# Mixing, routing, scattering and the experts' tables in one stage of four batches, with the bias added two tiles ahead and the square root first on ScalarE

## What was changed

The bias goes to the projection: GpSimd adds it to each x tile two tiles ahead and stores the sum in memory, and the mixing loads that sum in place of x. `combine`, `route` and the beginning of `experts` become `combine_and_route`, without loops: the tiles are done in batches of 16, 14, 12 and 8. One tile after a batch has been mixed VectorE routes it and GpSimd scatters it. Input tiles have three buffers in place of two. ScalarE writes both copies of a normalised row straight into the rows to be sent, and in each tile takes the square root before the rest of its work. A scan replaces the log-step prefix sums. The table of blocks and the fillers follow the last batch in the same stage.

```diff
@@ project_and_mix, sync and gpsimd
             def load(i, b):
                 sp.wait_ge(xn_ok[b], i)
+                sp.wait_ge(biased[b], i)
...
+            def add_bias(i, b):
+                pool.wait_ge(x_in[b], 16 * i + 16)
+                pool.wait_ge(xb_stored[b], 16 * i)
+                pool.tensor_tensor(xb[:, b, :], xt[:, b, :], bias[:, :], ALU.add).then_inc(biased[b], 1)
+                pool.wait_ge(biased[b], i + 1)
+                hold(pool)
+                pool.dma_start(xb_d[ds((2 * i + b) * P, P), :], xb[:, b, :]).then_inc(xb_stored[b], 16)
...
                 for b in range(2):
                     t = 2 * i + b
+                    if exists(i, b, 2):
+                        add_bias(i + 1, b)
                     pool.wait_ge(xT_ok[b], i + 1)
@@ combine and route become combine_and_route
+    E, B = EXPERTS, 3
+    BATCHES = ((0, 16), (16, 30), (30, 42), (42, NT))
...
+        def batch_due(t):
+            for k, (t0, t1) in enumerate(BATCHES):
+                if min(t1 + 1, NT - 1) == t:
+                    return k
@@ sync
+            for t in range(NT):
+                load(t)
+                for t0, t1 in BATCHES:
+                    if t == t1 + B:
+                        begin_output(t0, t1)
+            begin_output(*BATCHES[-1])
+            sp.wait_ge(table_ok, 1)
...
@@ gpsimd
-                    pool.tensor_tensor(xb[:, b, :], xt[:, b, :], bias[:, :], ALU.add).then_inc(biased[b], 1)
...
+            for k, (t0, t1) in enumerate(BATCHES):
+                pool.wait_ge(slots_ok, 3 * k + 3)
+                for c in range(2):
+                    pool.wait_ge(copied[c], t1)
+                hold(pool)
+                for t in range(t0, t1):
+                    for c in range(2):
+                        pool.indirect_dma_start(sent_d, bass.IndirectOffsetOnAxis(slot_i[:, t, c:c + 1], 0), rows[:, t, c, :], None,
+                                                bounds_check=E * CAP - 1, oob_is_err=False).then_inc(sent, 16)
@@ vector
-                    dve.tensor_scalar(xn[:, b, :], x2_t, mv[:, b, 0:1], rs[:, b:b + 1], ALU.subtract, ALU.mult).then_inc(xn_ok[b], 1)
...
+                dve.wait_ge(rs_ok, t + 1)
+                dve.scalar_tensor_tensor(shift[:, b:b + 1], mv[:, b, 0:1], -1.0, rs[:, b:b + 1], ALU.mult, ALU.mult).then_inc(shift_ok, 1)
+                k = batch_due(t)
+                if k is not None:
+                    route(k)
...
+            dve.wait_ge(counted_all, 1)
+            then(dve.tensor_tensor(counts[:, :], p_total[:, 0:E], region[:, :], ALU.add))
+            dve.tensor_copy(fill_i[:, :], counts[0:1, :]).then_inc(table_ok, 1)
@@ vector, route(k)
+                dve.tensor_tensor_scan(so_far[k][:, :, :].rearrange("p e t -> p (e t)"), resets[k][:, :, :].rearrange("p e t -> p (e t)"),
+                                       taken[k][:, :, :].rearrange("p e t -> p (e t)"), 0.0, ALU.mult, ALU.add).then_inc(chosen_ok, 1)
@@ scalar
+            def normalise(t, c):
+                b = t % 2
+                return act.activation(rows[:, t, c, 0:DIM], x2[:, t, :], ACT.Identity, bias=shift[:, b:b + 1], scale=rs[:, b:b + 1]).then_inc(copied[c], 1)
...
+            for t in range(NT):
+                deviation(t)
+                if t >= 1:
+                    normalise(t - 1, 1)
+                    keep_turned(t - 1)
+                if t >= 2:
+                    keep_logits(t - 2)
+                act.wait_ge(shift_ok, t + 1)
+                normalise(t, 0)
...
+                k = batch_due(t)
+                if k is not None:
+                    act.wait_ge(exponents_in, k + 1)
+                    w = BATCHES[k][1] - BATCHES[k][0]
+                    act.activation(equal[:, 0:w, :], work[:, 0:w, :], ACT.Exp).then_inc(exponents, 1)
@@ tensor
+                if k is not None:
+                    w = BATCHES[k][1] - BATCHES[k][0]
+                    pe.wait_ge(chosen_ok, k + 1)
+                    pe.matmul(p_rank[:, 0:w * E], ones[:, :], so_far[k][:, :, 0:w], start=True, stop=False)
+                    pe.matmul(p_rank[:, 0:w * E], upper[:, :], taken[k][:, :, 1:w + 1], start=False, stop=True).then_inc(ranked, 1)
```

More of the change, by code:

```diff
@@ L1188, in combine @@
[L1188 to L1204, removed]
-        block = ctx.enter_context(nc.Block())
-        @block.sync
[L1209 to L1235, removed]
-                    pool.tensor_tensor(xb[:, b, :], xt[:, b, :], bias[:, :], ALU.add).then_inc(biased[b], 1)
[L1238 to L1283, removed]
-                    dve.wait_ge(sd_ok[b], i + 1)
-                    dve.reciprocal(rs[:, b:b + 1], sd[:, b:b + 1]).then_inc(rs_ok[b], 1)
-                    if more:
-                        add_graph_part(*following)
-                    dve.wait_ge(rs_ok[b], i + 1)
-                    dve.wait_ge(turned[b], i)
-                    dve.wait_ge(kept[b], i)
-                    dve.tensor_scalar(xn[:, b, :], x2_t, mv[:, b, 0:1], rs[:, b:b + 1], ALU.subtract, ALU.mult).then_inc(xn_ok[b], 1)
@@ L1349, in route @@
-def route(nc, xn, x2, logits, sent_d, counts, out):
-    E, RB, W = EXPERTS, 5, 8
-    whole = NODES // (W * P)
-    pieces = [(W * j, W, P) for j in range(whole)]
-    pieces += [(r // P, 1, min(P, NODES - r)) for r in range(whole * W * P, NODES, P)]
-    with ExitStack() as ctx:
-        sb, ps, sem, sems, hold = tools(nc, ctx, "route")
-        out_begun = sem("out_begun")
+        xb, ag, xT = sb("xb", [P, B, DIM]), sb("agg", [P, B, AGG]), sb("xT", [P, B, KC * P])
+        rw = sb("rw", [P, KC, E])
@@ L1369, in route @@
-        before = [sb("before0", wide), sb("before1", wide)]
-        rows, slot_now = sb("rows", [P, RB, 2, SENT]), sb("slot_now", [P, RB, 2], I32)
-        p_rank, p_total = ps("rank"), ps("total")
-        counted, tri, own, exponents_in, exponents, chosen_ok, ranked, slots_ok, counts_ok = (
-            sem(n) for n in ("counted", "tri", "own", "exponents_in", "exponents", "chosen", "ranked", "slots_ok", "counts_ok"))
-        rows_ok, sent = sems("rows", RB), sems("sent", RB)
-        def over_experts(a):
-            return a.rearrange("p (t o) -> p t o", o=1).to_broadcast([P, NT, E])
@@ L1379, in over_nodes @@
-        def over_nodes(a):
-            return a.rearrange("p (o e) -> p o e", o=1).to_broadcast([P, NT, E])
+        prob, work, equal, index = (sb(n, [P, MOST, E]) for n in ("prob", "work", "equal", "index"))
+        chosen = sb("chosen", [P, 2, MOST, E])
+        most, total, first = sb("most", [P, MOST]), sb("total", [P, MOST]), sb("first", [P, MOST])
+        top, slot, slot_i = sb("top", [P, 2, MOST]), sb("slot", [P, MOST, 2]), sb("slot_i", [P, NT, 2], I32)
+        taken = [sb(f"taken{k}", [P, E, t1 - t0 + 1]) for k, (t0, t1) in enumerate(BATCHES)]
@@ new lines, in combine_and_route @@
+        so_far = [sb(f"so_far{k}", [P, E, t1 - t0 + 1]) for k, (t0, t1) in enumerate(BATCHES)]
+        resets = [sb(f"resets{k}", [P, E, t1 - t0 + 1]) for k, (t0, t1) in enumerate(BATCHES)]
+        TB, J, ENTRIES = BLK // P, NP // BLK, NBLK + 2
+        counts = sb("counts", [P, E])
+        filler = sb("filler", [P, TB, SENT])
+        cap_i, cap_f, cnt, step_i, step_f = sb("cap_i", [1, E], I32), sb("cap_f", [1, E]), sb("cnt", [1, E]), sb("step_i", [1, J], I32), sb("step_f", [1, J])
+        filled, nblk, ends = sb("filled", [1, E, J]), sb("nblk", [1, E]), sb("ends", [1, E])
@@ new lines, in combine_and_route @@
+        p_rank, p_total = ps("rank"), ps("count")
+        rw_in, counted, tri, own, out_begun, sent = (sem(n) for n in ("rw_in", "counted", "tri", "own", "out_begun", "sent"))
+        tile_in = sems("tile_in", B)
+        den_ok, rden_ok, gr_ok, xa_ok, x2_ok, stats_ok, mv_ok, sd_ok, rs_ok, shift_ok = (
+            sem(n) for n in ("den", "rden", "gr", "xa", "x2", "stats", "mv", "sd", "rs", "shift"))
+        copied = sems("copied")
+        mixed, turned, xT2_ok, routed, lg_ok = (sem(n) for n in ("mixed", "turned", "xT2", "routed", "lg"))
@@ L1385, in _, with load, begin_output @@
         def _(sp):
-            for t, w, n in pieces:
-                sp.dma_start(out[t * P:t * P + (w - 1) * P + n, :].rearrange("(w p) d -> p w d", w=w), x2[0:n, t:t + w, :]).then_inc(out_begun, 16)
-            sp.wait_ge(out_begun, 16 * len(pieces))
+            def load(t):
+                b = t % B
+                if t >= B:
+                    sp.wait_ge(xa_ok, t - B + 1)
+                    sp.wait_ge(mixed, t - B + 1)
+                sp.dma_start(ag[:, b, :], agg_d[t * P:t * P + P, :]).then_inc(tile_in[b], 16)
+                sp.dma_start(xT[:, b, :], xnT_d[t:t + 1, :, :].rearrange("o p n -> (o p) n")).then_inc(tile_in[b], 16)
+                sp.dma_start(xb[:, b, :], xb_d[t * P:t * P + P, :]).then_inc(tile_in[b], 16)
+            begun = 0
+            def begin_output(t0, t1):
+                nonlocal begun
+                whole = min(t1, NODES // P)
+                sp.wait_ge(x2_ok, t1)
```

(172 more changed lines are left out.)

260 lines of the change are left out of this document (117 added, 143 removed).

## What the kernel has to compute

```python
xn = _layernorm(x)
x = x + gnn(xn, edges) + (mix(xn) + b_out)       # graph attention, plus mixing that ends in a bias
flat = _layernorm(x)
probs = softmax(flat @ router_w.T)               # 8 experts
topk_probs, topk_idx = top_k(probs, 2)
gates = one_hot(topk_idx) * topk_probs / (sum(topk_probs) + 1e-9)
y_e = (silu(flat @ w1[e]) * (flat @ w3[e])) @ w2[e]
x = x + sum_e gates[:, e] * y_e
```

## Baseline

| | us |
|---|---|
| median of 3 executions | 2450.7 |
| the profiled execution | 2451.8 |
| span of its trace | 2449.9 |
| projection | about 20 to 330 |
| first and last addition of the mixing (L1271) | 1339.6 and about 1476 |
| chain of small VectorE operations of `route` | 1477 to 1505 |
| scatter (L1409) | 1505 to about 1640 |
| first weights of the experts asked for | 1671 |

### One profiled run, no edit

One profiled execution on the slowest core, in us unless ns is written; L12 is line 12 of the kernel. 1 busy time (PEld: TensorE's weight loads), 2 busy tenths in 40 slices (PEclk: granted clock), 3 DMA queues, 4 the chain that ended last, 5 costly groups with the idle time before them and its releaser, 6 DMA issues. The chain is left out here.

```text
span 2449.9 us, 46999 instructions
## 1 busy us (share of the span) xinstructions
PE 1999.6 (82%) x12040; PEld 1683.3 (69%) x12040; DVE 1694.9 (69%) x4295; ACT 1069.0 (44%) x2272; POOL 1183.2 (48%) x1240
## 2 busy tenths in 40 slices
PE   5999669888988989889887781004999999999997
PEld 4888546666666666666665671004999999999997
DVE  4888577777777777777775995113676666667675
ACT  2555333333333333333332442213666666666664
POOL 1333277777777777777773223750222222222222
PEclk8999878888888888888887875556999999999998
DMA  6222366666666666666664444216777767777775
GB/s 193 90 89 87 103 179 192 187 194 194 193 192 193 190 190 193 193 193 193 193 192 118 145 143 152 101 68 193 187 191 184 196 181 198 183 190 192 184 193 141
DMA packets 249311, 414.21 MB, mean 169 GB/s; under 512 B 48166, under 2 KB 171116, under 8 KB 249156
## 3 DMA queue, kind: packets, MB, share of 16 engines
q1 hardware_dynamic: 184900, 257.78, 33.1%
q0 software_dynamic: 64384, 156.14, 27.2%
HBM read 342.42 MB, written 73.02 MB: 170 GB/s over the span
## 5 line engine op out<-in xcount | busy, mean ns | idle before, releaser
L612 POOL DMA_INDIRECT edge_G<-node_table,edge_idx x784 | 760.5, 970 | 241.4 <-issue 235.6
L1594 POOL DMA_INDIRECT out_x<-ffn_y,ffn_tags x108 | 197.1, 1825 | 598.6 <-ACT ffn_y L1755 325.4
L887 PE MATMUL edge_O<-edge_G,edge_oh 128*128 128x264 f32 x1568 | 473.3, 465 | 0.0
L887 PEld LDWEIGHTS edge_O<-edge_G,edge_oh 128*128 128x128 f32 x1568 | 354.2, 233 | 75.5 <-issue 0.5
L851 PE MATMUL edge_R<-edge_erw,edge_oht 128*128 128x32 f32 x1582 | 219.3, 295 | 102.0 <-ACT edge_oht L785 101.8
L812 ACT ACTIVATE edge_W<-edge_q 128x56 f32<-128x56 f32 x112 | 24.8, 221 | 627.9 <-DVE edge_q L717 627.9
L851 PEld LDWEIGHTS edge_R<-edge_erw,edge_oht 128*128 128x128 f32 x1582 | 211.0, 214 | 125.8 <-issue 88.8
L1650 DVE TENSOR_TENSOR ffn_w_low<-ffn_w_whole,ffn_w_high 128x1368 fp32r<-128x1368 f32 x165 | 265.7, 1637 | 26.4 <-ACT ffn_w_high L1741 25.5
L1741 ACT ACTIVATE ffn_w_high<-ffn_w_whole 128x1368 fp32r<-128x1368 f32 x165 | 228.4, 1384 | 8.8 <-DMA ffn_w_whole<-in_w2T 6.8
L732 DVE TENSOR_TENSOR edge_G<-edge_G,edge_W 128x1792 f32<-128x1792 f32 x112 | 225.6, 2014 | 0.2 <-ACT edge_W L812 0.2
L1682 DVE TENSOR_TENSOR ffn_h_low<-ffn_h,ffn_h_high 114x512 fp32r<-114x512 f32 x162 | 112.2, 693 | 113.2 <-ACT ffn_h_high L1773 113.2
(11 more groups left out here) (296 smaller groups left out, 5756.6 us busy)
## 6 DMA issues: line engine op xcount, KB each, us to landing
edge_dstb<-in_dst_cols SPq DMA_DIRECT2D x114, 448.0 KB
ffn_w_whole<-in_w1T SPq DMA_DIRECT2D x56, 684.0 KB, 4.8
ffn_w_whole<-in_w3T SPq DMA_DIRECT2D x56, 684.0 KB, 6.3
ffn_w_whole<-in_w2T SPq DMA_DIRECT2D x56, 684.0 KB
aggregate<-edge_osum SPq DMA_DIRECT2D x112, 132.0 KB, 2.4
ffn_xr<-rows_by_expert SPq DMA_DIRECT2D x56, 258.0 KB, 2.7
edge_G<-node_table,edge_idx POOLq DMA_INDIRECT x784
node_table<-proj_proj POOLq DMA_DIRECT2D x50, 144.0 KB, 2.1
```

The lines of the kernel that those rows point to most:

```text
L612: pool.indirect_dma_start(G[:, b, t, :], None, table, bass.IndirectOffsetOnAxis(idx[:, half, b, t:t + 1], 0)).then_inc(gathered[b], 16)
L887: pe.matmul(pO[c][:, 0:AGG], oh[:, c, t, :], G[:, b, t, 0:AGG], start=(t == 0), stop=False)
L1594: pool.indirect_dma_start(out, bass.IndirectOffsetOnAxis(tags[:, b, tt, 0:1].bitcast(I32), 0), y[:, b, tt, :], None, bounds_check=NODES - ...
```

## On the chip

New time over old: 0.9484, so faster.

The changed kernel takes 2323.3 us (median of four, 2321.15 to 2326.61), the kernel before, on the same chip, 2449.5 us. The ratio is 0.9484, with a 95% interval of 0.9468 to 0.9501: 126 us less. The profiled execution took 2322.45 us, its span 2320.9 us.

A forecast was written before the change was run, and what follows sets the result against it. The prediction took the engines' waiting in turn, with mixing, routing, scatter and tables all on the path, as the bound. Overlap gains about 122 us, less 10 and about 5, leaving about 107: 2343 us, range 2315 to 2375.

The forecast's parts named there:

- the overlap: Between mixing and experts: GpSimd scatters while later tiles are mixed; experts start near 1545 in place of 1667, about 122 us gained.
- the first send: Scatter on GpSimd: batch one is ready near 1340 + 18 x 2.5 + 11 = 1396 us.
- routing a batch: Routing on VectorE: some thirty dependent operations at perhaps 0.3 us, with exponential and ranks about 11 us a batch.
- the start of the experts' stage: After scattering, landing and the barrier, the experts start near 1545 us in place of 1667.
- its deductions: Set against the 122 us gain: 10 us for clock and colliding transfers, another 5 us or so for the projection's addition.
- the sends: GpSimd's scatter: about 1.4 us for each of 100 indirect DMAs, from 1396 to near 1538 us.
- the end of the stage: After the sends end near 1538 us, landing and the barrier bring the experts' start to near 1545.
- The 10 us for clock and transfers: Mixing and scatter: TensorE's clock falling in the pauses for routing and transfers that collide cost 10 us by estimate.
- The faster tile: Mixing: VectorE gives the normalisation to ScalarE, so a tile takes about 2.5 us in place of 2.7.
- VectorE's nine tenths busy at either clock: Mixing before the change: VectorE is nine tenths busy, 2.7 us a tile, whether TensorE's clock is full or lower.
- The addition in the projection: Projection: GpSimd's addition of 728 ns can hold up VectorE, costing another 5 us or so.
- The case against: Mixing at lower clock, 4.1 us a tile, wins only 55 us; projection loses 65: about 2460 us. Chance of slower 0.03.

## Looking back

### Why the prediction was right, and where its steps were off

The forecast was 2343 us (2315 to 2375); the kernel took 2323.3 us, 126 us less than before in place of 107.

The main cause of the outcome is the overlap. Before, GpSimd's 100 indirect DMAs, 127 us from the first to the last, ran alone between the routing of all tiles and the experts; after, they start once 18 of the 50 tiles are mixed and the first 16 routed. With everything else of the change kept but all tiles in one batch, the kernel took 2395 us: the overlap is worth 72 us of the 126. The prediction named this, and its dates held nearly: the first send at 1396 us by forecast and at 1392.8 by the trace, 11 us of VectorE for routing a batch in both, the start of the experts' stage at 1545 before deductions and at 1539.1. From the first send on GpSimd sets the end: it waits for VectorE only twice, 1.8 and 3.0 us.

With its deductions, 10 us for a falling clock and colliding transfers and 5 us for the projection, the forecast put that stage at 1560 us, 21 us late. Of these, 16 us are the sends (142 and 10 us forecast, 136 us measured to the end of the last) and 8 us the first send (1401 in place of 1392.8); 3 us go the other way, because the end of the stage took 10 us after the last send in place of 7. The steps:

- The sends were put at 1.4 us each, 142 us in all. They took 0.98 us and 0.30 us to the next where nothing disturbed them. The trace of the kernel before had this already: 127.5 us from the first start to the last.
- The 10 us for clock and transfers came out nearly: 7.5 us by which the sends took longer than with one batch, 4.2 us of it in the two waits and 3.2 us in sends of 1015 ns in place of 983. After a pause for routing the granted clock is at its lower level (0.53) and two tiles take 3.6 and 2.7 us in place of 2.1, but the mixing runs beside GpSimd's work, and the mixing's delays reach the end only in those waits. What the clock alone is worth in them was not tried.
- The faster tile was put at 2.5 us, against 2.7, and laid wholly to the normalisation that leaves VectorE. Without the pauses it takes 2.14 us, against 2.76 before, so the first 18 tiles took 39 us in place of 45. By the steps of the two traces the normalisation is worth 0.15 us of the 0.62, about what was forecast for it; what the forecast left out is larger. GpSimd's addition of the bias beside VectorE and two increments a tile of a semaphore that nobody waits for are together 0.32 us, and a later start of the clamp 0.11, in part waits for loads. With one batch, the addition put back alone made a tile 0.25 us longer (2.38) and the increments put back alone 0.14 us (2.28). With the normalisation alone back on VectorE the kernel took 2322.65 us, the same, and an undisturbed tile 2.18 in place of 2.10: that run hides part of its share, since without it every other tile waits for TensorE anyway and GpSimd sets the end. No run puts all of them back together; the third input buffer and the square root moved ahead on ScalarE were not tried alone.
- VectorE's nine tenths busy at either clock, on which the prediction rested, count waiting as work. Before, tiles took 2.57 us while the clock was full (1354 to 1380 us) and 2.79 after that; the clamp took 171 ns in the first stretch and 440 in the second, with GpSimd's addition beside it.
- The addition in the projection was put at 5 us; leaving the bias out saved 6.4 us.

The case against, mixing at the lower clock throughout at 4.1 us a tile and 65 us lost in the projection, did not occur: the projection lost 10 us or more, and the slowest tiles after a pause took 3.6 us. The prediction gives no working for the 4.1 us.

The gain that needs no overlap, 56 us, is by the trace with one batch 30 us of mixing, 23 us between the last send and the experts, and 6 us between mixing and sends, less 3 us by which the mixing began later. Hiding the tables under the last sends is a small part: with the tables held back until all sends had landed the experts' loads came 5.4 us later after the last send, and the time, 2328 us, can't be told from 2323. By the traces the rest of the 23 us came with the stage that no longer ends between the last send and the tables, and with fillers that do not wait for the end of the table; neither was tried alone.

### What to carry to other kernels

Where one engine works alone for a long stretch on rows that others made earlier, cut those stages into batches and start it after the first batch: the date of the first piece and the rate of that engine then give the end, and delays of the others count only if they starve it. Ask of each reason for a faster stage what else left the stage with it; here a neighbour's addition and two idle increments were worth more (0.32 us a tile) than the instruction that was moved on purpose (0.15). And put a cause back where its engine is still the limit: in a kernel in which something else bounds the tile or the end, it seems to cost nothing.

### What the runs showed of the hardware

- An addition on GpSimd holds up some operations of VectorE that start while it runs. A clamp of 128x8 that started during the addition ended with it, to within 0.04 us, in 20 of 21 cases (0.64 us in the mean, 0.17 otherwise); a subtraction of two 128x256 tiles took 0.82 us in the 21 tiles in which it started during an addition and 0.42 in the others (592 ns in the mean of 50, 416 without the additions), and a product with a broadcast operand 619 ns in the mean in place of 424. An operation that started first kept its length (the clamp, 0.17 us), and the moments of a 128x256 tile did so even inside the addition (422 ns in 48 of 50 tiles). The Trainium skill, GPSIMD Engine Reference, section 1 (Specifications), says that the two engines share their interfaces to SBUF and contend where a VectorE instruction runs in a 2-port perf mode or has two inputs there. By that rule the subtraction and the product should suffer, and the traces agree; the clamp has one tile as its input, and no trace shows whether it runs in such a mode. Indirect DMAs on GpSimd beside the same product left it near its length (426 ns over the stage with sends, 424 with none).
- An increment of a semaphore as an instruction of its own between two dependent operations of VectorE is not free: two of them made a tile that VectorE bounds 0.25 us longer (1.98 to 2.23 us).
- From the end of GpSimd's last send to the first load of the next stage pass 13 us; when the stage ended with fillers issued by SyncE, 6 us passed from the last of those. The landing of the sends is not it: where VectorE waited for all of them, its wait ended 1.1 us after the last send did (1528.9 to 1530.0 us). What fills the difference the traces do not show.
